# Reordering small steps inside the head loop of a fused attention and mixture-of-experts block

### Which function is being tuned?

```python
def _L0_attn_ref(hidden_states, Wq, Wk_down, Wv_down, q_to_latent, v_up, Wout):
    Q = (hidden_states @ Wq.T).reshape(b, t, h, d)
    latent_k = hidden_states @ Wk_down.T
    latent_v = hidden_states @ Wv_down.T
    q_lat = jnp.einsum('bthd,hdl->bthl', Q, q_to_latent)
    logits = jnp.einsum('bthl,bsl->bhts', q_lat, latent_k) / math.sqrt(l)
    logits = jnp.where(causal[None, None], logits, jnp.float32(-1e+30))
    attn = jax.nn.softmax(logits, axis=-1)
    ctx_lat = jnp.einsum('bhts,bsl->bhtl', attn, latent_v)
    heads = jnp.einsum('bhtl,hld->bthd', ctx_lat, v_up)
    return heads.reshape(b, t, h * d) @ Wout.T
...
h = _layernorm(x, axis=-1) * (1 + ca) + sa
x = x + ga * _L0_attn_ref(h, ...)
h = _layernorm(x, axis=-1) * (1 + cb) + sb
x = x + gb * _L0_ffn_ref(h, ...)      # top-512 tokens for each of 16 experts, plus a shared part
```

### What was edited?

It moves steps inside the same loop on all engines; the work stays the same. SyncE: the table store of H2, in odd units, goes from k = 2 to k = 0. TensorE: at k = 6 of odd units the second transpose hT comes before outproj's first half. ScalarE: the maxima are stored ahead of the copy of UB (store_heads) at k = 1 and 5, and split_heads in even units goes from k = 7 to k = 2. VectorE: the qk splits in even units go from k = 1 and 2 to k = 2 and 3, and the inverses come ahead of the other steps of their k. GpSimd: the second hT in even units comes after the mask of head 0 rather than before it, split_heads in even units goes from k = 7 to k = 3, and normalise in odd units from k = 2 to k = 0.

```diff
@@ sync_program
-                    if b >= 2 and k == 2:
-
+                    if b >= 2 and k == 0:
                         store_h2(b - 2)
@@ tensor_program
+                    if k in (5, 6) and new2:
+                        hT(b + 2, k - 5, ("hTa", "hTb")[k - 5])
                     if k in (6, 7) and old and new:
                         outproj(b - 1, k - 6, ("outa", "outb")[k - 6])
-                    if k in (5, 6) and new2:
-                        hT(b + 2, k - 5, ("hTa", "hTb")[k - 5])
@@ scalar_program
-
+                if k == 1:
+                    store_max(u, 1)
+                if k == 5 and u + 1 < NU:
+                    store_max(u + 1, 0)
                 if k == 5:
                     store_heads(u, 0)
                 if k == 1 and u:
                     store_heads(u - 1, 1)
-                if k == 1:
-                    store_max(u, 1)
-                if k == 5 and u + 1 < NU:
-                    store_max(u + 1, 0)
...
-                    if k == (2 if u == NU - 2 else 7) and old:
+                    if k == 2 and old:
                         split_heads(u - 2)
@@ vector_program
+                if k == (3 if u == NU - 2 else 4) and u:
+                    inverses(u - 1)
...
-                    if k == 1 and new:
-                        qk(b + 1, 0, 0, "q0")
                     if k == 2 and old2:
                         moments2(b - 2)
                     if k == 2 and new:
+                        qk(b + 1, 0, 0, "q0")
+                    if k == 3 and new:
                         qk(b + 1, 0, 1, "k0")
...
-                if k == (3 if u == NU - 2 else 4) and u:
-                    inverses(u - 1)
@@ pool_program
-                if not odd and k == 0 and 2 <= b + 1 < NB:
-
-                    hT(b + 1, 1)
                 main(u, k)
                 if not odd:
+                    if k == 0 and 2 <= b + 1 < NB:
+                        hT(b + 1, 1)
                     if k == 0 and old2:
                         outproj(b - 2, 1)
...
-                    if k == (3 if u == NU - 2 else 7) and old:
+                    if k == 3 and old:
                         split_heads(u - 2)
...
                 else:
+                    if k == 0 and old and u < NU - 1:
+                        normalise(u - 2)
                     if k == 1 and new2:
                         moments(b + 2, d_mv1, rs, nm1, g_rs1)
-                    if k == 2 and old and u < NU - 1:
-
-                        normalise(u - 2)
```

### What did one profiled run look like?

One profiled execution on the slowest core, in us unless ns is written; L12 is line 12 of the kernel. 1 busy time (PEld: TensorE's weight loads), 2 busy tenths in 40 slices (PEclk: granted clock), 3 DMA queues, 4 the chain that ended last, 5 costly groups with the idle time before them and its releaser, 6 DMA issues.

```text
span 1178.6 us, 21664 instructions
## 1 busy us (share of the span) xinstructions
PE 1120.8 (95%) x7464; PEld 870.6 (74%) x7464; DVE 860.6 (73%) x2213; ACT 595.7 (51%) x1083; POOL 633.5 (54%) x669
## 2 busy tenths in 40 slices
PE   8889999999999898998889999999999999999997
PEld 5445656556556467887778888888888888888886
DVE  5687688888888579877957776767777667767562
ACT  2357667877876563221334455344455444454441
POOL 4124476676665543232435666665656565656644
PEclk8789799999999899999999999999999999999999
DMA  6647578878979444865345455655445655455631
GB/s 194 89 69 122 85 130 180 168 150 166 168 144 169 134 167 165 261 168 185 117 137 139 118 152 135 159 131 131 125 150 132 166 125 133 122 157 132 149 73 18
DMA packets 100333, 165.44 MB, mean 140 GB/s; under 512 B 18424, under 2 KB 65016, under 8 KB 98176
## 3 DMA queue, kind: packets, MB, share of 16 engines
q1 hardware_dynamic: 83360, 137.04, 46.2%
q0 software_dynamic: 14336, 25.70, 11.3%
q10 hardware_dynamic: 2528, 1.32, 0.8%
HBM read 103.71 MB, written 34.11 MB: 117 GB/s over the span
## 4 chain that ended last, share of the span: by engine, by line
PE 60%; DVE 11%; issue 8%; POOL 7%; DMA 6%; ACT 6%; ACTq 1%; SPq 0%; DVEq 0%; POOLq 0%
PE MB L552 14%; PE LB L552 14%; PE LB L866 8%; PE MB L866 7%; PE UB L682 4%; PE LB L644 3%; PE UB L552 3%; DMA QS<-NMl 3%; POOL out_y L1971 2%; PE XB L552 2%; DVE junk L1321 2%; PE MB L621 1%; ACT P L1016 1%; DMA XT<-hD 1%; ACT P L1018 1%
## 5 line engine op out<-in xcount | busy, mean ns | idle before, releaser
L1929 POOL TENSOR_TENSOR HTl<-HF,HTh 128x512 fp32r<-128x512 f32 x156 | 217.9, 1402 | 211.9 <-ACT HTh L1079 211.4
L1321 DVE CUSTOM_DVE_ANT_0 junk<-MB,MK 128x256 bf16<-128x256 f32 (+3 forms) x512 | 218.9, 483 | 50.9 <-PE MB L621 50.2
L1833 POOL TENSOR_SCALAR_AFFINE_SELECT P<-P 128x256 f32<-128x256 f32 x256 | 101.2, 419 | 163.7 <-ACT P L1018 163.5
L1971 POOL DMA_INDIRECT out_y<-EO,IDX x64 | 108.8, 1700 | 76.1 <-DVE EO L1789 66.0
L1090 ACT ACTIVATE SIL<-LB,gbT 128x512 f32<-128x512 f32 x64 | 44.0, 687 | 197.0 <-PE LB L552 191.8
L1016 ACT ACTIVATE P<-LB 128x768 f32<-128x768 f32 x128 | 104.0, 813 | 77.6 <-PE LB L644 76.0
L621 PE MATMUL MB<-KS,QS 48*128 48x256 f32 (+3 forms) x512 | 131.6, 366 | 9.3 <-DVE NM L1321 4.9
L644 PE MATMUL LB<-QS,KS 50*128 50x256 f32 (+3 forms) x512 | 125.4, 360 | 10.8 <-DMA QS<-NMl 6.0
L1079 ACT ACTIVATE HTh<-HF 128x512 fp32r<-128x512 f32 x156 | 98.0, 629 | 63.0 <-DVE HF L1690 62.8
L644 PEld LDWEIGHTS LB<-QS,KS 50*128 50x128 f32 x512 | 79.3, 191 | 60.2 <-issue 34.6
L621 PEld LDWEIGHTS MB<-KS,QS 48*128 48x128 f32 x512 | 81.2, 195 | 23.8 <-DVE NM L1321 12.3
(11 more groups left out here) (312 smaller groups left out, 3038.7 us busy)
## 6 DMA issues: line engine op xcount, KB each, us to landing
WR<-in_gw SPq DMA_DIRECT2D x16, 1024.0 KB
WR<-in_uw SPq DMA_DIRECT2D x16, 1024.0 KB
WR<-in_dw SPq DMA_DIRECT2D x16, 1024.0 KB
QS<-ST SPq DMA_DIRECT2D x96, 128.0 KB, 4.7
KS<-ST SPq DMA_DIRECT2D x90, 128.0 KB, 6.0
hD<-h SPq DMA_DIRECT2D x8, 1024.0 KB, 7.1
XT<-hD SPq DMA_DIRECT2D x7, 1024.0 KB, 8.3
X<-in_x SPq DMA_DIRECT2D x8, 512.0 KB, 6.5
```

The lines of the kernel that those rows point to most:

```text
L1321: m = e.tensor_tensor_reduce(junk[:, o:o + w], MB[:, o:o + w], MK[:, 512 - w:512], 1.0, -3e38, ALU.add, ALU.max, NM[:, k // 4, 4 * (k % 4) ...
L1833: m = e.affine_select(out=dd, in_=dd, compare_op=ALU.is_ge, fill=0.0, base=0, pattern=[[0, 2], [1, 128]], channel_multiplier=-1)
L1929: e.tensor_tensor(HTl[:, slot, :], hf_of(n)[:], HTh[:, slot, :].bitcast(F32), ALU.subtract).then_inc(g_ht, 1)
L1971: e.indirect_dma_start(out=out2, out_offset=bass.IndirectOffsetOnAxis(ap=IDX[x_ % 3][:, q:q + 1], axis=0), in_=EO[:, q, :], in_offset=None ...
```

### What were the times without the change?

| what | value |
| --- | --- |
| median of three runs | 1180.38 us (1178.17 to 1182.4) |
| the profiled execution's own time | 1180.38 us |
| its span in the trace | 1178.6 us |
| mean granted TensorE clock | 0.966 |
| PE busy | 1120.8 us (95%) |
| DVE busy | 860.6 us (73%) |
| POOL busy | 633.5 us (54%) |
| ACT busy | 595.7 us (51%) |

### What was predicted before the run?

TensorE was taken to set the attention stage's pace, so only its waits counted. Terms of 6.3 - 2.5 - 1 + 1 gave +3.8 us on 1180.4, so 1184.2 us, range 1177.5 to 1192.

### Did it help?

Run time went up by 1.1%.

| kernel | median of four runs | ratio to before, 95% interval | profiled execution | its span | mean granted clock |
| --- | --- | --- | --- | --- | --- |
| before | 1180.68 us | | 1180.38 us | 1178.6 us | 0.966 |
| changed | 1194.45 us | 1.0110 [1.0074, 1.0148] | 1189.41 us | 1187.7 us | 0.966 |

The changed kernel is 1.1% slower, about 13 us; the forecast was 3.8 us, and the time lies above the range. The executions of the changed kernel on record, thirteen in all, take 1188.4 to 1201.3 us, with a median of 1192.25 us. The profiled execution is near the short end, and carries 9.1 us of the difference in its span.

What follows compares the result with a forecast made beforehand.

Steps and rivals of the forecast that it cites:

- the term for SyncE's table store: Attention stage, SyncE: the move of the table store was counted as zero, together with the moves of split_heads.
- the earlier normalise, the later copies of UB and hl together: GpSimd's normalise, the UB copies and the correction hl behind a GpSimd mask pass: may cost 1 us.
- The swap: TensorE, k = 6 of odd units: second transpose waits about 1.3 us for ScalarE's copy; net 1.05 us in six units, +6.3 us.
- Storing the maxima ahead of the copy of UB: ScalarE sends the maxima about 0.4 us earlier, shortening TensorE's seven waits of 6.0 us in total: -2.5 us.
- The qk splits one head later: VectorE's burst at k = 1 of even units, spread over k = 2 and 3, may take 1 us off TensorE's 4.9 us wait.

### Why was the prediction wrong?

**The main cause** is a pair of moves: SyncE's store of the router table, with a load of modulation rows behind it, goes from k = 2 to k = 0 in odd units, and VectorE's inverses are put first in their k. The prediction counted the first as zero and did not name the second. With these two put back in the changed kernel the ratio to the kernel before falls from 1.0110 [1.0074, 1.0148] to 1.0026 [0.9988, 1.0065]; where normalise was back at k = 2 as well, from 1.0109 [1.0065, 1.0153] to 0.9992 [0.9971, 1.0013]. That is 10 us (0.0084 of 1181 us) and 14 us (0.0117 of it), and in both cases the intervals are apart. The two ratios of each comparison were not taken side by side; each is against the kernel before as measured beside it. Done alone on the kernel before, the pair costs 0.43% [0.06, 0.81], 5 us.

**How it costs.** The step that failed is the term for SyncE's table store, put at 0 us without a reason. SyncE has time, and the trace of the kernel before shows nothing waiting for the table store, so looking at either gives no price. But 896 KB now enter the DMA engines before transfers that others wait for in the same unit. With the pair alone, the 8 KB of low parts of the maxima landed 9.7 us after their issue in one unit (4.9 us before), and TensorE stood 3.79 us for them; over the stage it waited 15.4 us for them instead of 6.0. With more of the change present, the late transfer that is felt is the copy of the heads: with normalise alone undone, VectorE stood in the inverses for 12.8 us in five waits, and, since they now come first, its split of h2 and a transpose on TensorE stood behind them, 5.6 us in three waits. In the changed kernel itself the way is not shown: VectorE's wait for the heads falls from 7.3 to 1.6 us when the pair is put back, but the one trace of that kernel is of an execution as long as the changed kernel's.

**Normalise.** The prediction gave 1 us to the earlier normalise, the later copies of UB and hl together. In the changed kernel GpSimd waits 27.4 us in normalise for the spread inverses, 6.6 us at the longest, and TensorE then waits 12.2 us for exponentials. It is the most visible wait of the trace, and not the main cause: with normalise alone undone the time is the same, 1195.76 against 1194.45 us, and with normalise alone moved in the kernel before it is 1180.90 against 1182.59 us. A reading that fits, and that no run tests by itself: while the table store is early, the wait for the spread inverses stands in for the others, since the transfers have time to land where it delays the loop. With normalise undone TensorE's wait for the maxima grows from 1.8 to 6.6 us, and VectorE's for the heads from 7.3 to 12.8 us. With the store and the inverses back, early normalise does seem to cost: 1.0026 against 0.9992, 4 us, or 6.6 us by the medians of ten executions each on the same chip (1188.09 and 1181.48 us), of which six with early normalise are longer than the longest without. The intervals of the ratios overlap, so this part is likely and its size is open.

**The swap.** The prediction put 6.3 us on the second transpose that must wait for ScalarE's copy of the first. Alone on the kernel before, the wait is as it was sized, 7.6 us in six, and the kernel takes 0.34% [-0.02, 0.71] more, 4 us (6.3 us by the medians): the mechanism was right and the size in time is not refuted. In the changed kernel it is not the reason: the wait is 2.0 us in three units, and undoing the swap beside normalise gives 1.0110 where normalise alone gives 1.0109.

**The gains.** Storing the maxima ahead of the copy of UB was put at -2.5 us; alone it gives -0.28% [-0.61, 0.05], -3 us, of the forecast sign and size, though not told from nothing. The way was another, so the match is luck as far as the trace shows: TensorE's wait for the maxima, which was to shrink, went from 6.0 to 7.1 us. The qk splits one head later were put at -1 us; alone they give +0.27% [-0.03, 0.57], +3 us, again not told from nothing. TensorE's wait for the row maxima of VectorE did fall, from 4.9 to 3.1 us. If the loss is real, the trace has a reason for it that the prediction left out: SyncE starts the next stack when the k split is written, and the wait for the stored maxima grows from 6.0 to 10.5 us.

**The sum.** The prediction priced the steps one by one against the slack of the kernel before. All that is left when the store, the inverses and normalise are put back comes to -0.08% [-0.29, 0.13], that is -3.4 to +1.5 us. The prediction had nearly its whole +3.8 us in these moves, so its sum was too high there, while the total was too low for the pair that it did not price. The five pieces measured alone on the kernel before add up to 0.79% (0.43 + 0.34 + 0.27 + 0.03 - 0.28), the whole to 1.10%. The difference is within the intervals, so an interaction is suggested by the four ratios under the main cause and not shown by the sum.

**Left open.** The table store and the inverses were not tried apart. With the pair alone on the kernel before, VectorE's wait for HT is 3.0 us and TensorE's for the maxima 15.4 us, 12.6 us of it in the units in which the table is stored, which points to the store. What makes the spread inverses late is open too: with normalise alone moved GpSimd waits 11.4 us for them, and 28.3 us in the changed kernel with the store and the inverses put back. The moves of split_heads and of hl were not run alone; TensorE waits 3.7 us for hl in the changed kernel.

### What carries over to other kernels?

Price the move of a large transfer by what is issued behind it: list the small transfers that a busy engine waits for in the same stretch, their slack to the moment they are needed, and whether the large one now goes ahead. When a loop is held up in several places, the longest wait of the trace can stand in for others; undo it before believing it, and if nothing is won, look at what took its place. A wait that is free in one arrangement can cost once the transfer that it waits for is later: normalise early and alone waited 11.4 us at no cost, while in the changed kernel with the store and the inverses put back it waited 28.3 us, and the time was likely longer for it.

### What did the runs show of the hardware that had not been expected?

A short wait of TensorE could cost more than its length, because the granted clock fell behind it. With normalise alone undone, a wait of 2.10 us for VectorE is followed by three stretches of 2 us at 0.50, which is 1.2 GHz; with the store and the inverses moved alone, the stretch behind the wait of 3.79 us is at 0.50 as well, and in the changed kernel the two stretches behind the wait of 3.56 us are at 0.54 and 0.50. It happens in the kernel before too, behind a wait of 2.17 us for the maxima at 386.85 us:

```profile
388.00:390.00 2.00, 2.00 (x17) 0.51 (x16) 1.93 (x8) 2.00 (x6) 1.11 (x3) 0.65 0.99 377
390.00:392.00 2.00, 2.00 (x16) 1.03 (x8) 0.69 (x4) 0.36 (x2) 1.92 (x2) 0.50 0.41 143
```

Not every wait is followed by a fall. With the store and the inverses moved alone, the clock stayed full behind one of 2.56 us:

```profile
384.91 0.38 PE L643 MATMUL LB<-QS,KS 50*128 50x256 f32 x1 [2.56 <-DMA QS<-NMl]
...
386.00:388.00 2.00, 2.00 (x21) 0.68 (x22) 1.60 (x8) 1.18 (x4) 1.05 (x3) 1.00 0.87 109
```

Over whole executions the mean clock was 0.966 before, 0.959 with the store and inverses moved alone, 0.958 with the swap alone and 0.954 with normalise and the swap undone, the slowest profiled execution of all at 1202.98 us. The whole-execution mean does not explain the changed kernel's own profile, where it is 0.966 as before. The second surprise is the time that 8 KB can take to land: 9.7 us behind 896 KB and the copies of the stacks, all from the other issuing engine, against 4.9 us where the 896 KB came later.
